# Layer 0 attention: a quad's output transposes and products one slot later, and the value-output weights prepared at slot 12

## The edit

TensorE does a quad's transposes at slot 4q+9 and its products at 4q+11, where it was 4q+8 and 4q+10. The high and low copies go from 4q+9 to 4q+10, and y from 4q+11 to 4q+12. The next group's wvo is folded and split at slot 12 of a group in place of slot 6. One slot is added at the end. The scaling (o_scaled0) stays at 4q+8.

```diff
-SLOTS_0 = range(FIRST0, UNITS0 + 8)
+SLOTS_0 = range(FIRST0, UNITS0 + 9)
...
-                    if prep0(n, 7) is not None:
-                        pe.wait_ge(a0.wvl, prep0(n, 7) + 1)
+                    if prep0(n, 13) is not None:
+                        pe.wait_ge(a0.wvl, prep0(n, 13) + 1)
...
-                if due(n, 8) is not None:
-                    otrans0(due(n, 8))
-                if due(n, 10) is not None:
-                    oproj0(due(n, 10))
+                if due(n, 9) is not None:
+                    otrans0(due(n, 9))
+                if due(n, 11) is not None:
+                    oproj0(due(n, 11))
...
-                if prep0(n, 6) is not None:
+                if prep0(n, 12) is not None:
                     pe.wait_ge(a0.tpl, n - 2)
                     fold_v(5)
...
-                if due(n, 9) is not None:
-                    o_high0(due(n, 9))
+                if due(n, 10) is not None:
+                    o_high0(due(n, 10))
                 if prep0(n, 5) is not None:
                     wq_high(prep0(n, 5))
-                if prep0(n, 6) is not None:
-                    wvo_high(prep0(n, 6), 5)
+                if prep0(n, 12) is not None:
+                    wvo_high(prep0(n, 12), 5)
...
-                if due(n, 9) is not None:
-                    o_low0(due(n, 9))
-                if due(n, 11) is not None:
-                    y_added0(due(n, 11))
+                if due(n, 10) is not None:
+                    o_low0(due(n, 10))
+                if due(n, 12) is not None:
+                    y_added0(due(n, 12))
...
                 if prep0(n, 6) is not None:
                     wq_low(prep0(n, 6))
-                    wvo_low(prep0(n, 6), 5)
+                if prep0(n, 12) is not None:
+                    wvo_low(prep0(n, 12), 5)
```

## What the kernel has to compute

```python
x = layernorm(x + L0_attn(x))     # x: 4 x 512 x 256; 16 heads
x = layernorm(x + L0_ffn(x))
x = layernorm(x + L1_attn(x))
x = layernorm(x + L1_ffn(x))

def L0_attn(x):                   # causal attention with low-rank queries, keys and values
    q = rmsnorm(x @ Wqa, q_a_ln_w) @ Wqb          # 16 heads of 128 + 64 (the 64 with rope)
    ckv = x @ Wkva                                # 64 compressed + 64 rope
    kv = rmsnorm(ckv[..., :64], kv_a_ln_w) @ Wkvb # 16 heads of 128 keys + 128 values
    attn = softmax(mask(q @ k.T * 192 ** -0.5))
    return (attn @ v).reshape(4, 512, 2048) @ Wo
```

## The kernel as it stood

| | before |
|---|---|
| median of 3 runs | 1494.46 us (1493.42 to 1501.04) |
| profiled execution | 1495.22 us, span 1493.4 us |
| PE busy | 1305.6 us (87%) |
| DVE busy | 1038.6 us (70%) |
| ACT busy | 859.4 us (58%) |
| POOL busy | 724.0 us (48%) |
| chain that ended last | PE 73%, DVE 9%, issue 8%, POOL 6%, ACT 3%, DMA 1% |

### One profiled run, no edit

One profiled execution on the slowest core, in us unless ns is written; L12 is line 12 of the kernel. 1 busy time (PEld: TensorE's weight loads), 2 busy tenths in 40 slices (PEclk: granted clock), 3 DMA queues, 4 the chain that ended last, 5 costly groups with the idle time before them and its releaser, 6 DMA issues.

```text
span 1493.4 us, 28753 instructions
## 1 busy us (share of the span) xinstructions
PE 1305.6 (87%) x10122; PEld 1084.2 (73%) x10122; DVE 1038.6 (70%) x2002; ACT 859.4 (58%) x2293; POOL 724.0 (48%) x852
## 2 busy tenths in 40 slices
PE   5458998999999978785999999999999999968775
PEld 4347887887888864444888888888888888854444
DVE  2536666666666765765688877887878788756776
ACT  6246666665666634333576666676766666744443
POOL 0176776776787603444344444444444444333343
PEclk9679999999999988997999999999999999998998
DMA  7110210210101010001000100020000000000000
GB/s 263 46 50 16 65 44 16 65 43 16 23 16 43 16 50 30 1 0 46 1 1 2 68 1 1 1 68 2 1 2 1 22 2 1 1 1 1 15 14 29
DMA packets 14264, 40.47 MB, mean 27 GB/s; under 512 B 2992, under 2 KB 7600, under 8 KB 12976
## 3 DMA queue, kind: packets, MB, share of 16 engines
q1 hardware_dynamic: 14128, 38.69, 8.4%
HBM read 28.20 MB, written 2.10 MB: 20 GB/s over the span
## 4 chain that ended last, share of the span: by engine, by line
PE 73%; DVE 9%; issue 8%; POOL 6%; ACT 3%; DMA 1%; DVEq 0%; POOLq 0%; SPq 0%; ACTq 0%
PE ps L860 62%; PE ps L952 5%; POOL fhl L467 3%; PE ps L1061 2%; PE ps L1086 2%; PE ps L972 1%; DVE ft L643 1%; DVE bnst L598 1%; POOL rstd L454 1%; DVE y L670 1%; DVE fhf L648 1%; DMA lraw<-in_wlora 1%; DVE fxn L614 0%; DVE p L1572 0%; PE ps L488 0%
## 5 line engine op out<-in xcount | busy, mean ns | idle before, releaser
L1429 DVE TENSOR_TENSOR pTl<-ps,pTh 128x1024 f16<-128x1024 f32 (+3 forms) x128 | 105.4, 823 | 127.5 <-ACT pTh L1193 127.4
L780 POOL TENSOR_TENSOR swp<-swp,sinq 64x1024 f32<-64x1024 f32 x31 | 75.5, 2435 | 136.2 <-DMA swp<-qf 136.0
L860 PE MATMUL ps<-fxh,wug 128*128 128x512 f16 x256 | 104.3, 407 | 42.0 <-DVE fhf L648 36.6
L1175 ACT ACTIVATE E<-ps,negm 128x512 f32<-128x512 f32 (+3 forms) x256 | 132.5, 528 | 3.0 <-DVE negm L1423 3.0
L1250 ACT ACTIVATE E<-ps,negm 128x128 f32<-128x128 f32 (+3 forms) x256 | 132.9, 532 | 0.0
L467 POOL TENSOR_TENSOR fhl<-fhf,fhh 128x512 fp32r<-128x512 f32 x64 | 82.8, 1294 | 97.0 <-ACT fhh L556 97.0
L1193 ACT ACTIVATE pTh<-ps 128x1024 f16<-128x1024 f32 (+3 forms) x128 | 90.2, 704 | 63.7 <-PE ps L952 60.8
L1423 DVE TENSOR_REDUCE negm<-ps 128x2 f32<-128x1024 f32 (+3 forms) x128 | 104.8, 819 | 29.7 <-PE ps L860 27.0
L860 PE MATMUL ps<-mask,identb 128*128 128x128 bf16 x512 | 118.1, 231 | 0.0
L1558 DVE TENSOR_REDUCE negm<-ps 128x2 f32<-128x256 f32 (+3 forms) x128 | 104.8, 818 | 15.2 <-PE ps L860 14.9
L860 PE MATMUL ps<-kTh,qh 128*128 128x256 f32 (+2 forms) x256 | 103.3, 403 | 8.5 <-ACT qf L1185 7.2
(11 more groups left out here) (249 smaller groups left out, 5114.0 us busy)
## 6 DMA issues: line engine op xcount, KB each, us to landing
swp<-qf SPq DMA_DIRECT2D x64, 128.0 KB, 2.3
wraw<-in_ffn SPq DMA_DIRECT2D x8, 768.0 KB, 4.6
raw<-in_w1qkv SPq DMA_DIRECT2D x4, 1024.0 KB, 4.9
rawabs<-in_ffn_abs SPq DMA_DIRECT2D x3, 1024.0 KB, 13.8
xraw<-in_xT SPq DMA_DIRECT2D x1, 2048.0 KB, 7.6
rawqn<-in_w0qn SPq DMA_DIRECT2D x4, 512.0 KB, 3.8
rawo<-in_w0o SPq DMA_DIRECT2D x4, 512.0 KB, 4.8
y<-in_x SPq DMA_DIRECT2D x1, 2048.0 KB, 12.1
```

The source lines that it names most:

```text
L780: nc.gpsimd.tensor_tensor(swp[64:128, w], swp[64:128, w], sinq[64:128, :].unsqueeze(1).broadcast_to([64, 2, S]), ALU.mult).then_inc(s_rope ...
L860: return nc.tensor.matmul(o, l, rr, start=start, stop=stop)
L1175: last = nc.scalar.activation(E0[:, n % 2, j, 0:kw(i)], o[:, 0:kw(i)], ACT.Exp, bias=negm[:, n % 4, j:j + 1], accum_out=lsum[:, n % 8, j:j ...
L1429: nc.vector.tensor_tensor(pTl0[:, n % 3, :, 0:width], o[:, :, 0:width], pTh0[:, n % 3, :, 0:width], ALU.subtract).then_inc(a0.tpl, 1)
```

## On the chip

Change in run time: +4.5%.

The kernel became slower: 1564.35 us median (1561.63 to 1571.62, 4 runs) against 1497.03 us (4 runs) before, a ratio of 1.0448, 95% interval [1.04, 1.0495]. That is 67 us more; 38 were forecast, and the range ended at 1552 us.

The account below looks back on a forecast made before the run. The prediction took TensorE to bound layer 0's attention. Stalls of 45 us plus value-weight waits of up to 1.8 us in three groups, less some 6 us of today's waits and a few for order, gave +38 us: 1532 us, range 1506 to 1552.

Parts of the forecast that it names:

- TensorE bounds the attention, and the change can win back at most 7 us: Layer 0's attention: TensorE busy 78.74 of 80 us; waits the change touches are small, so at most 7 us won back.
- TensorE will stand for y and oTl: Behind the odd slot, two points per quad, 32 quads: stalls of 1.1 or 0.3 us, 64 x 0.7 = 45 us.
- The value-output weights at slot 12: Value weights prepared at slot 12 of a group: an added wait of up to 1.8 us in each of three groups.
- The sum, about +38 us: Whole kernel: 45 us of stalls plus value-weight waits, less some 6 us of today's waits and a few for order.
- The other side, 1489 us: At the moved transposes and products: if VectorE's step has already ended, only osb and oTl waits go, about 1489 us.

## Looking back

### Why the prediction had the right sign and too small a size

**The main cause of the measured loss is a collision of VectorE with GpSimd that the prediction did not have.** The ternary steps are two short operations of VectorE (L1475 and L1477) that quantize feed-forward weights in 24 of the even slots. Moving the low copy of the outputs (oTl) into the even slots put it ahead of them, so they started 0.6 us later, and in ten of the 24 slots GpSimd had by then begun a rope step (its work on the rotary part of the queries). Steps of 0.34 and 0.48 us then took up to 2.54 and 2.67 us. All 24 pairs took 57 us of VectorE in place of 21.5. pTl is VectorE's low copy of the transposed probabilities, which waits for ScalarE's high copy, pTh. With the ternary steps placed ahead of pTl, where VectorE waited anyway and L1477 took its short length each time, the kernel took 1524.55 us; as memsets in the unchanged place, 1525.18 us. Both are 25 us over the kernel before (1499.62 us beside them), where the change as made is 67 us over it. The collision is thus worth about 42 of the 67 us; by the intervals of the ratios with the change (1.04 to 1.0495) and with the memsets (1.016 to 1.0194), between 31 and 50 us.

How these VectorE steps reach TensorE: the odd unit's maxima stand behind them, its exponentials behind the maxima, and the next query projection waits for these, by 3.2 us in seven cases. After each of the seven the granted clock fell to 0.50, which is 1.2 of 2.4 GHz, and matmuls of 0.40 us took 0.63 us. In the 80 us from 400 us the clock was 0.96 with the change and 1.00 once the ternary steps stood ahead of pTl.

Point by point:

- *TensorE bounds the attention, and the change can win back at most 7 us.* Neither borne out nor refuted. With the same order on TensorE and the output steps ahead of pTh and pTl, the kernel took 1490.24 us, ratio 0.9948 [0.9923, 0.9973], 10 us faster than before, with 4 to 12 us in the interval. In its trace the waits for osb fell from 4.3 to 0.8 us and those ahead of projections, which the bound left out, from 13.7 to 10.3 us.
- *TensorE will stand for y and oTl, since both come behind pTl, by 1.1 us behind a tile of four blocks and 0.3 us behind one of three, 45 us in all.* The mechanism was right. The term was too large: such waits measured 0.89 us (oTl) and 0.97 us (y) behind four blocks and 0.17 and 0.28 us behind three, and 17.7 + 12.4 = 30 us in all. Putting oTh, oTl and y ahead of pTh and pTl took the loss away, and y alone behind pTl costs 21 us (1511.13 against 1490.24 us).
- *The value-output weights at slot 12 cost up to 1.8 us in each of three groups.* Too large, and no row gave the 1.8: moved alone they gave 1500.14 us, ratio 1.0005 [0.9989, 1.0022], at most 3 us, and with the whole change TensorE waited 1.8 us for them in all.
- *The sum, about +38 us.* Here it failed. Without the collision the change costs 25 us, so the terms that were named add up to less than was forecast; the 42 us on top came from the ternary steps, which the sum took as unmoved and put at nothing. It looked at what TensorE waits for, not at what the moved oTl pushes on VectorE. That the sign came out right is due to the waits for oTl and y; the larger part of the loss was not foreseen.
- *The other side, 1489 us, if VectorE were done in time.* The reordered kernel, in which it is, showed it: 10 us less than before, where 1489 stood for 5 us less (than 1494.46 us). That 1490.24 is so near 1489 is in part luck, since the kernel before measured 1500.59 us beside it.

The parts, from differences of medians against before: -10 us for the move on TensorE with the output steps done first, +35 us for oTl and y behind pTl and oTh behind pTh (25 + 10), +42 us for the collision.

Why steps on VectorE last as long as GpSimd's is told by the Trainium skill, "SBUF — State Buffer", section "Who interferes with whom": a VectorE instruction with two inputs in SBUF contends with a GpSimd instruction that reads it, so do those in two-port modes, and whichever comes second is blocked until the first has ended. The trace agrees: with the change, a step of GpSimd started at 467.13 us and took 2.38 us; VectorE's L1475 started at 467.16 and took 2.50 us in place of 0.34. In the kernel before, L1477 started at 423.02, GpSimd's step at 423.20, and L1477 kept its 0.48 us. Memsets, started while such a step ran, took 0.27 us each time.

That the clock has only two levels is told by the Trainium skill, "TensorE: Matmul & The Clock Gate", "Part 1: The HAM clock gate (the "warmup" mystery)". The trace agrees: around the wait that ended at 473.43 us, the granted clock was 1.00 from 470 to 472 us and 0.50 from 474 to 476 us.

What stays open: how exactly the 42 us divide between waits and clock. Two estimates are near each other. TensorE's busy time, 1328.5 us with the change, was 1308.6 us with the ternary steps ahead of pTl, which suggests about 20 us for the clock, but busy ends of matmuls are modelled. Taken in steps of 1 us over the attention, what the granted clock lacked of 1.00 adds up to 17 us with the change and to 2 us with the ternary steps ahead of pTl, so some 15 us. The waits ahead of projections fell between the same two from 30.7 to 6.0 us.

### What to carry to other kernels

When an operation moves to another slot, list for each engine what now stands behind it there, and follow those steps too, not only the moved one. An operation whose data is ready early belongs ahead of one that waits for another engine: here that order alone turned a loss of 67 us into a gain of 10. Steps like the two ternary ones need a place where GpSimd is idle, or where VectorE would wait anyway, as ahead of pTl. Compare the start times of both engines before the move: here a margin of 0.18 to 0.46 us was all that kept them apart.

### What the runs showed that was not expected

A blocked VectorE step counts as busy and not as idle. The loss doesn't show among VectorE's waits but in a maximum of 2671 ns beside a minimum of 483 ns of one and the same line (L1477), and a move of 0.6 us decided between the two. With the ternary steps one slot later, in the odd slots, its median rose to 2480 ns, from 484 in the kernel before, and the time was 1545.53 us.
